# Query and key preparation of a pair of heads with three products instead of four, and the causal mask applied by GpSimd instead of TensorE

**Trace summary.** How to read it: one execution, slowest core, us unless ns; L and a number is a source line. 1 busy time by engine, 2 the same in 40 slices (tenths; PEclk the granted TensorE clock), 3 DMA queues, 4 the chain that set the end, 5 groups by cost and what they waited for, 6 DMA issues and landing times.

```text
span 475.1 us, 7577 instructions
## 1 busy us (share of the span) xinstructions
PE 426.1 (90%) x2810; PEld 222.1 (47%) x2810; DVE 307.1 (65%) x607; ACT 227.7 (48%) x352; POOL 197.4 (42%) x205
## 2 busy tenths in 40 slices
PE   0977797894989999999998999999999999999991
PEld 0533342331445434445344355555566666665561
DVE  5297549353698416885249899856577765576654
ACT  2555541543434565445655256645443455444440
POOL 3267573225451167241465523423134432244325
PEclk9998989997999999999999899999999999999998
DMA  9943050000110101000111111000000000000001
GB/s 213 207 102 81 12 128 23 1 22 1 29 39 4 43 22 24 22 23 2 46 23 36 32 44 46 24 1 0 1 2 0 1 1 1 1 11 12 22 1 45
DMA packets 27316, 16.09 MB, mean 34 GB/s; under 512 B 14096, under 2 KB 26128, under 8 KB 27280
## 3 DMA queue, kind: packets, MB, share of 16 engines
q1 hardware_dynamic: 22608, 14.29, 12.4%
q10 hardware_dynamic: 4672, 1.31, 1.5%
HBM read 8.26 MB, written 1.05 MB: 20 GB/s over the span
## 4 chain that ended last, share of the span: by engine, by line
PE 68%; DVE 20%; ACT 4%; issue 4%; POOL 2%; DMA 1%; POOLq 0%; SPq 0%; DVEq 0%; ACTq 0%
PE PS L862 16%; PE PS L864 15%; PE PS L866 15%; DVE MXB L1326 8%; PE PS L1038 6%; PE PS L972 4%; PE PS L1006 3%; ACT PT L753 2%; PE PS L943 2%; DVE RAW L1387 2%; DMA X<-in_L_attn_x_dram 1%; PE PS L1085 1%; DVE BITS L1391 1%; DVE STG L1318 1%; PE PS L891 1%
## 5 line engine op out<-in xcount | busy, mean ns | idle before, releaser
L753 ACT ACTIVATE PT<-PS,nrm 128x1024 f32<-128x1024 f32 (+3 forms) x96 | 86.3, 901 | 109.0 <-PE PS L1025 81.4
L1326 DVE TENSOR_REDUCE MXB<-PS 128x1 f32<-128x512 f32 (+3 forms) x152 | 91.4, 655 | 20.9 <-PE PS L978 11.5
L631 POOL TENSOR_TENSOR QQ<-PT,QQ 128x512 f16<-128x512 f32 x32 | 37.0, 1156 | 86.1 <-ACT QQ L853 86.1
L972 PE MATMUL PS<-KK,QQ 128*128 128x512 f16 (+3 forms) x192 | 53.1, 337 | 15.3 <-issue 6.2
L862 PE MATMUL PS<-QQ,KK 128*128 128x512 f16 (+3 forms) x192 | 63.7, 332 | 0.0
L864 PE MATMUL PS<-QQ,KK 128*128 128x512 f16 (+3 forms) x192 | 63.2, 329 | 0.0
L866 PE MATMUL PS<-QQ,KK 128*128 128x512 f16 (+3 forms) x192 | 63.0, 328 | 0.0
L544 POOL TENSOR_TENSOR QQ<-STG,QQ 128x512 f16<-128x512 f32 x32 | 36.3, 1157 | 33.5 <-ACT QQ L726 33.5
L839 ACT ACTIVATE PT<-PS,SM 128x512 f32<-128x512 f32 x32 | 22.0, 688 | 58.7 <-PE PS L866 58.7
L562 POOL TENSOR_TENSOR DQ<-RAW,SG 128x1024 f32<-128x1024 f16 x12 | 23.0, 1913 | 46.2 <-DVE RAW L1396 40.3
L1038 PE MATMUL PS<-PT,V 128*17 128x512 f32 (+3 forms) x384 | 41.7, 508 | 0.0
(11 more groups left out here) (192 smaller groups left out, 894.9 us busy)
## 6 DMA issues: line engine op xcount, KB each, us to landing
KK<-KST SPq DMA_DIRECT2D x32, 128.0 KB, 2.4
X<-in_L_attn_x_dram SPq DMA_DIRECT2D x2, 512.0 KB, 5.5
RAW<-L_ffn_gate_W_packed_dram SPq DMA_DIRECT2D x4, 256.0 KB, 3.6
KK<-KR SPq DMA_DIRECT2D x8, 128.0 KB, 2.4
KK<-KR SPq DMA_DIRECT2D x4, 256.0 KB, 4.2
RAW<-n_L_ffn_up_W_packed_dram SPq DMA_DIRECT2D x4, 256.0 KB, 2.9
RAW<-L_ffn_down_W_packed_dram SPq DMA_DIRECT2D x4, 256.0 KB, 2.7
out_dram<-X SPq DMA_DIRECT2D x8, 128.0 KB, 1.7
```

What stands on the lines that cost most here:

```text
L631: nc.gpsimd.tensor_tensor(IH[:, k % 3, 1, :], itr[:, k % 2, :], IH[:, k % 3, 0, :], ALU.subtract).then_inc(m_lo, 1)
L753: nc.scalar.activation(PT[:, k % 2, 2 * p:2 * p + 2, 0:w], PS[:, 2 * p:2 * p + 2, 0:w], ACT.Exp, scale=ESC).then_inc(s_ex, 1)
L972: mm = nc.tensor.matmul(PS[:, b, w * i:w * i + w], QQ[:, n % 3, h0 + i, 0, 128 * s:128 * s + 128], KK[:, g % 2, h0 + i, 0, k0:k1], start=( ...
L1326: V_.tensor_reduce(MXB[:, n % 2, part, s, h0:h0 + nh], bank(aux_bank("unit", u), nh * (k1 - k0)).rearrange("p (h t) -> p h t", h=nh), AX.X ...
```

**Starting point.**

| what | before |
|---|---|
| median of 3 runs | 475.82 us (475.25 to 477.11) |
| profiled execution: time / span | 476.89 us / 475.1 us |
| TensorE (PE) busy | 426.1 us, 90% |
| VectorE busy | 307.1 us, 65% |
| ScalarE busy | 227.7 us, 48% |
| GpSimd busy | 197.4 us, 42% |
| mean granted TensorE clock | 0.978 of full speed |
| first key product / first score product | 25.5 us / 48.0 us |
| last mask product on a score | 330.9 us |
| DMA of a key tile, SBUF to SBUF (128 KB), issue to landing | 2.4 us median |

**Reference program.**

```python
x = L0_attn_x                                   # (1, 1024, 256)
c_kv = xn @ W_dkv;  x_dq = xn @ W_dq            # xn = layernorm(x); 128 latent features
k_rope = rope(xn @ W_kr, cos, sin)              # 64, shared by all heads
q_nope = einsum('bsk,hkc->bhsc', x_dq, W_qc)    # 16 heads, 64
q_rope = rope(einsum('bsk,hkr->bhsr', x_dq, W_qr), cos, sin)
k_nope = einsum('bsk,hkc->bhsc', c_kv, W_uk)
v = einsum('bsk,hkd->bhsd', c_kv, W_uv)
score = q_nope @ k_nope.T + q_rope @ k_rope.T   # per head
score = where(tril, score, -inf)
out = (softmax(score / sqrt(16)) @ v) @ W_o
x = x + layernorm(out)
x = x + layernorm(down(gelu(gate(xn2)) * up(xn2)))   # xn2 = layernorm(x), 4-bit weights
```

**Patch.** For each pair of heads the plain and the rotated query components are now separate products, N and R, each for both heads at once (64 rows a head), so that with K there are three. The rotated part needs its halves swapped. For the first four pairs the swapped product S is still made by TensorE, in four column strips of 32; from the fifth on VectorE multiplies R by cosine and by sine, four DMAs move the sine product to swapped rows, and GpSimd subtracts. Since two heads now lie in one tile, high and low parts are written to QR and QN and placed into QQ by four DMAs for each pair. The matmul that added the mask to the scores of an edge is gone; GpSimd writes zeros into the 128 diagonal columns of the exponentials (cut), two heads at a time, and the product with the values waits for it. The mask matmuls in the maxima stay. The shared rotated keys of both halves of the sequence are now made at once, in 64-row strips, two products of 512 columns being laid side by side; before, the second half was made with four full float32 products between the first scores. The factors of the first weights are worked out in two stages, and two of the four value products and the weight splitting of later heads are moved into the steps. All lists of steps are new. The code below is cut; of what is left out, the lists of steps, the loads and the setup order are the larger parts.

```diff
+        WR = WP[:, 0:2048].rearrange("p (s q c) -> p s q c", s=2, q=PR)
+        WN = WP[:, 2048:4096].rearrange("p (s q c) -> p s q c", s=2, q=PR)
+        WUK = WP[:, 4096:6144].rearrange("p (s q c) -> p s q c", s=2, q=PR)
+        QR = WP[:, 6144:8192].rearrange("p (a s t) -> p a s t", a=2, s=2)
 
         WG = [WGT[:, 4096 * s:4096 * s + 4096].rearrange("p (k n) -> p k n", k=2) for s in range(2)]
...
+        EDGES = [k for k, (n, b) in enumerate(QUADS) if b >= 4 * (n % 2)]
...
+        EARLY = [("R", 2), ("S", 2), ("N", 2)]
+        FIRST_JOBS = [("K", 0), ("K", 1), ("R", 0), ("S", 0), ("R", 1), ("S", 1), ("N", 0), ("N", 1),
+                      ("K", 2), ("K", 3)] + EARLY
...
+            def swap(m):
+
+                sp.wait_ge(s_rs, m + 1)
+                if m >= 2:
+                    sp.wait_ge(s_rot, m - 1)
+                if m >= SWAPS + 2:
+                    sp.wait_ge(ld_sw[m % 2], 64 * ((m - SWAPS) // 2))
+                for r in range(4):
+                    o = r ^ 1
+                    sp.dma_start(STG[32 * o:32 * o + 32, 4 + m % 2, :],
+                                 STG[32 * r:32 * r + 32, 2 + m % 2, :]).then_inc(ld_sw[m % 2], 16)
+
+            def query_rows(m, src, row, part, done):
+
+                n, p = divmod(m, 2)
                 for e in range(2):
-                    r = slice(64 - 64 * e, 128 - 64 * e)
-                    sp.dma_start(KK[r, g % 2, 2 * p + e, :, 512 * hf:512 * hf + 512],
-                                 KST[r, m % 3, :, :]).then_inc(ld_k[m % 2], 16)
-
-            load_codes(0)
-            load_codes(1)
-            sp.wait_ge(s_plo, 3)
-            rope_rows(0, 0, slice(0, 512))
-            place_keys(0)
-            place_keys(1)
+                    sp.dma_start(QQ[row:row + 64, n % 3, 2 * p + e, part, :],
+                                 src[64 * e:64 * e + 64, m % 2, part, :]).then_inc(done, 16)
+
+            def place_queries(m):
+
+                n, p = divmod(m, 2)
+                part = LO if m < SWAPS else BOTH
+                if m >= 2:
+                    sp.wait_ge(ld_q[p], 64 * n)
+                if n >= 3 and p == 0:
+                    sp.wait_ge(s_sc, 2 * (LAST[n - 3] + 1))
+                sp.wait_ge(s_nl, m + 1)
+                query_rows(m, QN, 64, part, ld_q[p])
+                sp.wait_ge(s_lo, m + 1)
+                query_rows(m, QR, 0, part, ld_q[p])
...
             def rotate(m):
 
-                n, p = divmod(m, 2)
-                a, b, w = (STG[:, 3 * (m % 2) + k, :] for k in range(3))
-                if m >= 2:
-                    pool.wait_ge(s_rs, 3 * (m + 1))
-                    pool.wait_ge(s_klo, m + 1)
-                    if dequantized[0]:
-                        pool.wait_ge(s_deq, dequantized[0])
-                    nc.gpsimd.tensor_tensor(a[0:64, :], a[0:64, :], w[0:64, :], ALU.add)\
-                        .then_inc(s_rot, 1)
-                    pool.wait_ge(s_rot, 2 * m - 3)
-                    nc.gpsimd.tensor_tensor(b[64:128, :], b[64:128, :], w[64:128, :], ALU.add)\
-                        .then_inc(s_rot, 1)
-                if m == 0:
-                    pool.wait_ge(s_rot3, 2)
+                a = STG[:, m % 2, :]
+                pool.wait_ge(ld_sw[m % 2], 64 * ((m - SWAPS) // 2 + 1))
+                pool.wait_ge(s_rc, m + 1)
+                nc.gpsimd.tensor_tensor(a, a, STG[:, 4 + m % 2, :], ALU.subtract).then_inc(s_rot, 1)
+
+            def query_low(m):
+
                 pool.wait_ge(s_qhi, m + 1)
-                for e in range(2):
-                    i = nc.gpsimd.tensor_tensor(QQ[:, n % 3, 2 * p + e, 1, :], (a, b)[e],
...
+            def cut(k, p):
+
+                pool.wait_ge(s_ex, 2 * k + p + 1)
+                o = PT[:, k % 2, 2 * p:2 * p + 2, 0:128]
+                nc.gpsimd.affine_select(out=o, in_=o, compare_op=ALU.is_ge, fill=0.0, base=0,
+                                        pattern=[[0, 2], [1, 128]],
+                                        channel_multiplier=-1).then_inc(s_cut, 1)
 
...
+            def nope_high(m):
+
+                act.wait_ge(s_aux, made("N", m))
+                if m >= 2:
+                    act.wait_ge(ld_q[m % 2], 64 * (m // 2))
+                nc.scalar.activation(QN[:, m % 2, 0, :], bank(jobbank("N", m)), ACT.Copy,
+                                     scale=1.0 / WS).then_inc(s_nh, 1)
+
             def query_hi(m):
 
-                n, p = divmod(m, 2)
-                act.wait_ge(*((s_rot2, m + 1) if m < 2 else (s_rot, 2 * m - 2)))
-                if m < 2:
-                    act.wait_ge(s_rot3, m + 1)
-                if n >= 3 and p == 0:
-                    act.wait_ge(s_sc, 2 * (LAST[n - 3] + 1))
-                for e in range(2):
-                    i = nc.scalar.activation(QQ[:, n % 3, 2 * p + e, 0, :],
-                                             STG[:, 3 * (m % 2) + e, :], ACT.Copy)
-                i.then_inc(s_qhi, 1)
+                act.wait_ge(s_rot, m + 1)
+                if m >= 2:
+                    act.wait_ge(ld_q[m % 2], 64 * (m // 2))
+                nc.scalar.activation(QR[:, m % 2, 0, :], STG[:, m % 2, :], ACT.Copy)\
+                    .then_inc(s_qhi, 1)
 
             def whi(j):
...
+            def key_rope(j):
+                for k in range(2):
+                    for hf in range(2):
+                        mm = nc.tensor.matmul(PS[64 * hf:64 * hf + 64, SETUP_BANKS[2 + j], :],
+                                              (KR2, KR2S)[j][:, k, :], xT[hf][:, k, :],
+                                              start=(k == 0), stop=(k == 1),
+                                              tile_position=(0, 64 * hf))
...
 
                 st, m = aux_before(use)
-                if st == "job":
-                    pe.wait_ge(*((s_rs, turned(m)) if m % 4 else (s_kn, m // 4 + 1)))
+                done = {"weights": s_wfr, "shift": s_mte, "unit": s_mx, "values": s_vs, "K": s_kn, "N": s_nl,
+                        "R": s_rc if m < SWAPS else s_rs, "S": s_rs}[st]
+                pe.wait_ge(done, m + 1)
+
+            def qjob(kind, m):
+
+                n, p = divmod(m, 2)
+                g, hf = divmod(n, 2)
+                b = jobbank(kind, m)
+                if (kind, m) not in FIRST_BANKS:
+                    aux_free((kind, m))
+                if m == 4:
+                    pe.wait_ge(s_ulo, 2)
+                    pe.wait_ge(s_wlo, 5)
+                q, cols = 2 * g + p, slice(512 * hf, 512 * hf + 512)
+                x = [(CK if kind == "K" else XD)[:, s, cols] for s in range(2)]
+                w = [{"K": WUK, "N": WN, "R": WR, "S": WR}[kind][:, s, q, :] for s in range(2)]
+                if kind != "S":
+                    split_mm(bank(b), w, x).then_inc(s_aux, 1)
                 else:
-                    pe.wait_ge({"rope": s_rkf, "weights": s_wfr, "shift": s_mte, "unit": s_mx}[st],
-                               m + 1)
-
-            def rope(i):
-
-                aux_free(("rope", i))
-                for k in range(2):
-                    mm = nc.tensor.matmul(bank(aux_bank("rope", i)), (KR2S, KR2)[i][:, k, :],
-                                          xT[1][:, k, :],
-                                          start=(k == 0), stop=(k == 1))
-                mm.then_inc(s_rk, 1)
-
-            def qjob(j):
-
-                n, p, kind = j // 8, j % 8 // 4, KINDS[j % 4]
-                g, hf = divmod(n, 2)
-                o = bank(jobbank(j))
-                if j in LATER_JOBS:
-                    aux_free(("job", j))
-                if j == 16:
-                    pe.wait_ge(s_ulo, 4)
-                    pe.wait_ge(s_wlo, 8)
-                    pe.wait_ge(s_wsw, 16)
-                q, cols = 2 * g + p, slice(512 * hf, 512 * hf + 512)
-                if kind in "AB":
-                    w = [WQ[:, s, 2 * q + (kind == "B"), :] for s in range(2)]
-                else:
-                    w = [(WUK if kind == "K" else WSW)[:, s, q, :] for s in range(2)]
-                x = CK if kind == "K" else XD
-                split_mm(o, w, [x[:, s, cols] for s in range(2)]).then_inc(s_aux, 1)
+                    for i, (a, c) in enumerate(((0, 0), (0, 1), (1, 0))):
+                        for r in range(4):
+                            o = r ^ 1
+                            mm = nc.tensor.matmul(PS[32 * r:32 * r + 32, b, :],
+                                                  w[a][:, 32 * o:32 * o + 32], x[c],
+                                                  start=(i == 0), stop=(i == 2),
+                                                  tile_position=(0, 32 * r))
+                    mm.then_inc(s_aux, 1)
 
             def wjob(j):
...
                 if k == FIRST[n] and h == 0:
-                    pe.wait_ge(s_lo, 2 * (n + 1))
                     for a in range(2):
+                        pe.wait_ge(ld_q[a], 64 * (n + 1))
                         pe.wait_ge(ld_k[a], 32 * (n + 1))
-                edge = b >= 4 * hf
```

(157 more changed lines are left out.)

588 lines of the change are left out of this document (304 added, 284 removed), and 14 rows, old and new, of the table UNIT_STEPS.

**Outcome.** Change in run time: -5.4%.

The changed kernel takes 450.51 us (median; 448.42 to 451.99) against 475.53 us for the kernel before in the same comparison: a ratio of 0.946, 95% interval 0.942 to 0.951, so 25 us less. The prediction of 463 us (455 to 473) had the direction and half of the size.

A forecast was written before the change was run, and what follows sets the result against it. TensorE was taken as the bound where the change acts; some 10 of 15.3 us saved there plus some 3 us before the first scores make 13 us, so 475.8 minus 13, about 463 us, range 455 to 473.

The forecast's parts named there:

- the 3 us before the first scores: Before the first scores: key rotation in strips and earlier factors give back some 3 us, less the queries' extra DMA hop.
- the price of the product saved for each pair: On TensorE, twelve pairs lose a product of three matmuls: 36 times 0.21 us, another 7.6 us.
- the price of the cuts: On GpSimd, 64 cuts of 256 elements should take about 0.45 us each, 29 us, which it can carry.
- the one on the beginning: In the beginning, work taken from TensorE shortens time only where it also shortens the chain of products, VectorE and ScalarE.
- The mask matmuls: On TensorE, at 32 edges of 4 heads, 128 mask matmuls of 0.06 us go: 7.7 us.
- in full for the middle: From 120 us on, where TensorE is the bound, work taken from it should shorten the time nearly in full.
- 10 of its 15.3 us: Of the 15.3 us TensorE loses in mask matmuls and products, some 10 us was expected to reach the end.
- The new waits: Exponentials, then cut, then values, and queries through a DMA: these waits can leave short gaps on TensorE.
- The way to a slower kernel: Cuts queued on in-order GpSimd hold the values product and TensorE: 31 us against 15 saved, about 491 us; slower 0.07.

**Why the prediction missed half of the gain.**

The kernel became faster by 25 us where 12.5 were forecast. The direction, the 3 us before the first scores, the price of the product saved for each pair and the price of the cuts (GpSimd's zeroing of the exponentials above the diagonal) were right. What was missed is a second chain, on another engine; and of the two kinds of work taken from TensorE, one was worth much less than its length.

**The main cause.** The scores of the second group of heads cannot start before VectorE has reduced the group's 27 row maxima. In the kernel before the first of them ran at 67.6 us and the group began at 87.0 us; after, 54.0 and 75.7 us. With only the steps of these maxima put back to their old places, on the changed kernel, the time rose from 450.5 to 459.2 us: 8.7 of the 25 us, the largest part that a run isolated, without a matmul more or less. It is an effect of the new preparation, not of the list of steps alone: the kernel before with nearly the same early list took 481.5 us beside 475.7, since its queries for the second group were not there before 65.8 us. The step that failed is the one on the beginning: it was said to gain only where the chain of products, VectorE and ScalarE gets shorter, and was given some 3 us, all before the first scores. The stretch before the first scores gave 2.7 us, so that figure was right. The stretch behind it, from the first scores to the third group, gave 15.3 us, and the prediction had no term for it beyond its share of TensorE's work, some 4.4 us (32 of the 128 mask matmuls and 4 of the 12 products). Its condition was the right one, a shorter chain through VectorE; it was not followed to the chain of the second group. The profile before showed it: TensorE busy for 35.8 of 45 us from 75 us on, and VectorE's maxima as 30% of the chain of waits between 47 and 88 us.

**The product saved for each pair of heads** was put at 7.6 us for the last twelve pairs. With those 36 matmuls issued again on the changed kernel the time was 457.7 us, so 7.2 us: right, and paid nearly in full.

**The mask matmuls** were put at 7.7 us on TensorE. With them put back and the cuts gone the kernel took 453.1 us: 2.6 us. In the kernel before, the exchange alone gave 475.5 us beside 476.1, nothing. The term was sized as work and not as time: a 0.06 us matmul at the end of a score leaves, when it goes, a gap in front of the next wait. In the kernel before, TensorE's waits for VectorE's maxima rose from 5.7 to 9.9 us with the exchange; in the changed kernel, from the third group to the feed-forward part, the mask matmuls added 4.4 us of work and only 2.1 us of time. So "in full for the middle" holds for the one kind of work and not for the other. The prediction let 10 of its 15.3 us for both parts reach the end, which is close to the measured sum (7.2 + 2.6 = 9.8), but for a wrong reason, so this is luck: the discount was meant for new waits on GpSimd and DMA, and for exponentials that less work covers. In that same stretch TensorE's weight loads waited for exponentials for 18.4 us with the mask matmuls and without them, and for VectorE's maxima for 4.9 us with and 7.1 us without.

**The new waits** stayed away. With no mask on the scores at all, neither cut nor matmul, the kernel took 451.3 us, not apart from 450.5. The forecast price of a cut, 0.45 us, was 0.453. The way to a slower kernel, cuts queued behind additions that wait for the swap DMAs, did not occur: no matmul is listed with a wait for a cut, and TensorE's weight loads waited for cuts five times, for 1.0 us in all.

**The rotation on GpSimd** keeps a cost that the prediction did not look at. The changed kernel has TensorE idle for 5.0 us at 100 us, because GpSimd is silent for 12.7 us around an all-reduce and the rotation it owes is behind it; the granted clock over the next 12 us is 0.74, so at its lower level for some 6 of them. The kernel before has a wait of 6.2 us that ends at 115 us behind the same all-reduce, so this is no loss by the change, but a gain that was left. With the swapped product kept on TensorE for all pairs, 9.2 us more of work for it, the time was only 1.2 us higher, as the stall and the slow stretch were gone.

**What stays open.** Mask, product and early maxima make 2.6 + 7.2 + 8.7 = 18.5 us by medians, if they add, and another 2.7 us came before the first scores: 3.8 of the 25 us were not isolated. By the spans of the profiled executions the three make 2.3 + 6.1 + 7.8 = 16.2 us, and 7.3 of 26.2 us are left. Most of that lies between the scores of the second group and those of the third, a stretch that became 6.7 us shorter. The late maxima took only 0.3 us of it back, the repeated product 0.8 us, the mask matmuls nothing. The rows of the kernel before and after for this stretch:

```profile
87.03:141.63 54.60, 46.27 (x295) 19.11 (x296) 30.48 (x63) 23.66 (x33) 25.11 (x21) 0.94 0.08 20
```

```profile
75.68:123.57 47.89, 41.65 (x263) 16.47 (x260) 24.94 (x56) 22.48 (x31) 18.63 (x21) 0.93 0.37 86
```

TensorE is busy for 4.6 us less and idle for 2.1 us less. It has 8 blocks of query and key products there and had 13, which is 3.2 us at 0.65 us a block, and 16 mask matmuls less, 1.0 us. That these are the cause in this stretch is argued, not shown. The four full-width float32 matmuls for the shared rotated keys, two blocks of some 1.8 us, stood between the scores of the first group, and a wait of TensorE of 2.7 us for VectorE ends there at 58 us; both are gone. That stretch gave 8.6 us and the late maxima alone take 7.7 of it back, so beyond letting the maxima begin early there is little left for them.

**What to carry to other kernels.**

Price a removed instruction by the wait behind it: a block of work between two scores was worth its whole length (7.2 of 7.8 us), a small matmul at the end of a score a third (2.6 of 7.7 us) or nothing. Before summing what the fullest engine loses, look for a chain on another engine that gates a stage (here 27 reductions before a group's scores), and ask what the change does to the time at which that chain can start. And an early place in an in-order list helps only when the operands are there: nearly the same list was worth 8.7 us in one kernel and cost 5.8 us in the other.

**What the runs showed of the hardware.**

**GpSimd's all-reduce silences it for 13 to 14 us.** The instruction takes 0.38 us, but GpSimd is idle for 5.68 us before and 6.68 us after it, waiting for nothing that the profile shows, in the changed kernel, and for 5.76 and 7.72 us in the kernel before: 12.7 and 13.9 us with the instruction. The Trainium skill, GPSIMD Engine Reference, section Instruction dispatch, says that the first call of a freshly loaded kernel pays about 6 us without a visible instruction; the idle time ahead of the all-reduce agrees. That the idle time behind it is a second load was not shown.

**TensorE's clock after a stall.** After 5.0 us of idle time its 512-column matmuls started 0.40 to 0.43 us apart until about 106 us, then 0.21 again: the levels of 1.2 and 2.4 GHz. In the kernel without the stall the granted clock of the same 12 us was 1.00 instead of 0.74.

**VectorE beside GpSimd.** In the kernel before, the same subtraction of 512 columns with both inputs in SBUF took 0.69 us at 30.8 us, with GpSimd idle, and 2.01 us at 55.8 us, while GpSimd worked on 768-column subtractions. The Trainium skill, SBUF — State Buffer, section Who interferes with whom, says that a VectorE instruction with two SBUF inputs contends with a GpSimd instruction that reads SBUF; these rows agree. VectorE's multiplications with one input from PSUM took 0.68 and 0.67 us right behind it, at 57.7 and 58.3 us, beside another such subtraction of GpSimd.
